# Inverse sums in PSUM, q's softmax by tanh, buffers of three places and new instruction orders in a transformer block

### What is the reference?

```python
# x: 8 batches of 512 tokens, D = 128; 16 heads of width 8, 2 codes per head; fp32
xn = layernorm(x)
# attention
q, k, v = heads(xn @ w_qkv.T)
q = softmax(einsum(q, code) * scale, axis=codes) * scale        # over 2 codes
k_exp = exp(k' - max over tokens of k')                         # k' = einsum(k, code) * scale
kv = cumsum(k_exp x v) / (cumsum(k_exp) + 1e-9)                 # over tokens
attn = einsum(q, kv) @ w_out.T
# feed-forward, each linear with blockwise FP4 (16 wide) rounding of input and weight
ffn = fp4_linear(silu(fp4_linear(xn, w_gate)) * fp4_linear(xn, w_up), w_down)   # 352 wide
out = x + attn + ffn
```

### What was edited?

The sums of exp(k) are inverted alone, in PSUM, with no factor for q's sums. q's softmax over two codes becomes 1 + tanh of plus and minus half the difference, up to a constant factor, which goes into the eviction of o. The floors of the block maxima are a maximum over a pair instead of a tensor_scalar. Ten buffers get a third place (batch modulo 3). Three of the four groups of unread products (3, 2 and 2 of them) go. The last tile to be transformed goes by chunks of 128 columns. All engines' lists have a new order, with other PSUM banks. Three batches (0, 1, 7) have v times exp(k) on VectorE, in both kernels. The list of changes of function table is as long as before.

```diff
-        def q_relu(b, k):
-            nc.scalar.activation(q_rel[:, b % 2, :, 0:QC], qkv_in(k)[:, :, 0:QC], ACT.Relu)
-            return nc.scalar.activation(q_rel[:, b % 2, :, QC:HC], qkv_in(k)[:, :, 0:QC], ACT.Relu, scale=-1.0)
+        def q_tanh(b, k):
+            nc.scalar.activation(q_t[:, b % 3, :, 0:QC], qkv_in(k)[:, :, 0:QC], ACT.Tanh, scale=-0.5)
+            return nc.scalar.activation(q_t[:, b % 3, :, QC:HC], qkv_in(k)[:, :, 0:QC], ACT.Tanh, scale=0.5)
...
-        def q_exp(b, k):
-            return nc.scalar.activation(ps[:, k, EQ:SQ].rearrange("p (j c) -> p j c", j=TILES), q_rel[:, b % 2, :, :], ACT.Exp, scale=-1.0)
...
-        def q_sum(k):
-            return nc.vector.tensor_reduce(q_sums(k), ps[:, k, EQ:SQ].rearrange("p (j c h) -> p j h c", j=TILES, c=CODE), AX.X, ALU.add)
...
-        def denominators(b, k):
-            for c in range(CODE):
-                last = nc.vector.scalar_tensor_tensor(out=den[...][:, :, c, :], in0=kv[:, b % 2, :, KV + c * HEADS:KV + (c + 1) * HEADS],
-                                                      scalar=DEN_EPS, in1=q_sums(k), op0=ALU.add, op1=ALU.mult)
...
+        def sum_log(b):
+            return nc.scalar.activation(den_ln[:, b % 2, :, :], k_sums(b), ACT.Ln, bias=tiny[:, 0:1])
+
+        def sum_guess(b, k):
+            return nc.scalar.activation(inverses(k), den_ln[:, b % 2, :, :], ACT.Exp, scale=-1.0)
+
+        def sum_ratio(b, k):
+            return nc.vector.scalar_tensor_tensor(out=den_p[:, :, :], in0=k_sums(b), scalar=DEN_EPS, in1=inverses(k), op0=ALU.add, op1=ALU.mult)
+
+        def sum_inverse(b, k):
+            return nc.vector.scalar_tensor_tensor(out=inverses(k), in0=den_p[:, :, :], scalar=2.0, in1=inverses(k), op0=ALU.subtract, op1=ALU.mult)
+
+        def q_scaled(b, k):
+            return nc.vector.scalar_tensor_tensor(out=q_n[:, b % 2, :, :], in0=q_t[:, b % 3, :, :], scalar=1.0, in1=inverses(k), op0=ALU.add, op1=ALU.mult)
...
         def x_floor(b):
-            return nc.vector.tensor_scalar(x_max[:, b % 2, :], x_abs[:, :], GRID_MAX * MIN_SCALE, None, op0=ALU.max)
+            return nc.vector.tensor_reduce(x_max[:, b % 3, :], x_abs[:, :, :], AX.X, ALU.max)
```

The head of ScalarE's list, from the second batch's eviction on, without its waits (the same list in both, then in the order of each):

```diff
-            q_relu(1, 0)
-            x_square(1, 7)
-            x_normalised_act(3)
-            x_evict(2, 3)
-            w_evict(0, 2)
-            k_exp(1, 0)
-            x_evict(3, 4)
-            xq_evict(0, 7)
-            w_evict(1, 2)
-            xq_evict(1, 3)
-            q_exp(1, 0)
-            nc.scalar.preload_act_table_set(SILU_SET)
+            x_square(1, 1)
+            x_normalised_act(3)
+            w_evict(0, 0)
+            k_exp(0, 2)
+            xq_evict(0, 7)
+            k_exp(1, 4)
+            nc.scalar.preload_act_table_set(SILU_SET)
```

More of the change, by code:

```diff
@@ L80, in block_kernel @@
         shift = sb("shift", [P, BATCHES, TILES])
[L81 to L86, removed]
+        xn = sb("xn", [P, 3, T])
+        x_abs = sb("x_abs", [P, TILES * XB, 2])
+        xn_t = sb("xn_t", [P, 3, T])
+        x_max = sb("x_max", [P, 3, TILES * XB])
+        x_recip = sb("x_recip", [P, 3, TILES * XB])
+        x_r = sb("x_r", [P, 3, TILES * XB])
         yx = sb("yx", [P, 2, T])
@@ L446, in den_log @@
[L446 to L456, removed]
@@ new lines, in _ @@
+            h_scaled(6, 2, 2).then_inc(yh_done, 1)
+            pool.wait_ge(kexp_done, 7)
+            kv_products(6).then_inc(kvm_done, 1)
+            pool.wait_ge(qh_done, 15)
+            h_dequant(6, 0, 2).then_inc(hq_done, 1)
+            pool.wait_ge(kvm_done, 5)
+            kv_prefix(6, 1).then_inc(prefix1_done, 1)
+            pool.wait_ge(qh_done, 16)
+            h_dequant(6, 2, 2).then_inc(hq_done, 1)
+            pool.wait_ge(prefix1_done, 7)
+            kv_prefix(6, 2).then_inc(prefix2_done, 1)
@@ new lines, in _ @@
+            act.wait_ge(kshift_done, 4)
+            k_exp(3, 4).then_inc(kexp_done, 1)
+            act.wait_ge(xqT_done, 5)
+            xq_evict(4, 3).then_inc(xqev_done, 1)
+            act.wait_ge(denlog_done, 3)
+            sum_guess(2, 1).then_inc(denguess_done, 1)
+            act.wait_ge(h_done, 13)
+            h_square(0, 2, 1, 0).then_inc(sqh_done, 1)
+            act.wait_ge(xnT_done, 5)
+            x_evict(4, 5).then_inc(xnt_done, 1)
+            nc.scalar.preload_act_table_set(SILU_SET)
@@ new lines, in _ @@
+            silu(6, 3, 0).then_inc(silu_done, 1)
+            act.wait_ge(gate_done, 28)
+            silu(6, 2, 5).then_inc(silu_done, 1)
+            act.wait_ge(gate_done, 29)
+            silu(7, 0, 2).then_inc(silu_done, 1)
+            act.wait_ge(yh_done, 12)
+            act.wait_ge(qh_done, 11)
+            act.wait_ge(silu_done, 28)
+            h_square(4, 0, 2, 5).then_inc(sqh_done, 1)
+            act.wait_ge(hqT_done, 15)
+            hq_evict(3, 3, 7).then_inc(hqev_done, 1)
+            silu(7, 2, 0).then_inc(silu_done, 1)
@@ new lines, in _ @@
+            act.wait_ge(qh_done, 14)
+            act.wait_ge(yh_done, 15)
+            h_square(6, 0, 2, 5).then_inc(sqh_done, 1)
+            act.wait_ge(oT_done, 4)
+            o_evict(3, 2).then_inc(ot_done, 1)
+            act.wait_ge(kmax_done, 7)
+            q_tanh(6, 3).then_inc(qtanh_done, 1)
+            v_evict(6, 3).then_inc(vev_done, 1)
+            act.wait_ge(hrec_done, 16)
+            h_rscale(6, 2, 2).then_inc(hr_done, 1)
+            nc.scalar.preload_act_table_set(LOG_SET)
@@ new lines, in _ @@
+            h_square(7, 0, 1, 2).then_inc(sqh_done, 1)
+            act.wait_ge(kvmpsum_done, 3)
+            act.wait_ge(yh_done, 18)
+            h_square(7, 3, 1, 4).then_inc(sqh_done, 1)
+            act.wait_ge(hqT_done, 27)
+            hq_evict(6, 2, 5).then_inc(hqev_done, 1)
+            act.wait_ge(kvtotal_done, 7)
+            sum_log(6).then_inc(denlog_done, 1)
+            hq_evict(6, 0, 7).then_inc(hqev_done, 1)
+            h_rscale(7, 2, 1).then_inc(hr_done, 1)
+            act.wait_ge(denlog_done, 7)
@@ new lines, in _ @@
+            h_product(0, 2, 0).then_inc(h_done, 1)
+            dve.wait_ge(denrec_done, 1)
+            q_scaled(0, 1).then_inc(qn_done, 1)
+            h_product(0, 3, 6).then_inc(h_done, 1)
+            dve.wait_ge(kmaxT_done, 3)
+            k_max_negated(2, 0).then_inc(knegmax_done, 1)
+            dve.wait_ge(h_done, 4)
+            h_max_of(0, 3, 1).then_inc(hmax_done, 1)
+            dve.wait_ge(up_done, 6)
+            h_product(1, 2, 1).then_inc(h_done, 1)
+            kv_total(1, 3).then_inc(kvtotal_done, 1)
@@ L1607, in _ @@
-            denominators(3, 6).then_inc(den_done, 1)
-            dve.wait_ge(yh_done, 8)
-            dve.wait_ge(up_done, 18)
-            h_product(4, 1, 3).then_inc(h_done, 1)
+            h_product(3, 0, 3).then_inc(h_done, 1)
+            h_reciprocal(2, 0, 2).then_inc(hrec_done, 1)
+            dve.wait_ge(xn_done, 7)
+            x_absmax(6).then_inc(xabs_done, 1)
+            dve.wait_ge(sqh_done, 7)
+            h_shift(2, 2, 2, 6).then_inc(sh_done, 1)
+            dve.wait_ge(qkv_done, 5)
@@ new lines, in _ @@
+            dve.wait_ge(kmaxT_done, 7)
+            k_max_negated(6, 0).then_inc(knegmax_done, 1)
+            dve.wait_ge(hmax_done, 16)
+            h_reciprocal(6, 2, 2).then_inc(hrec_done, 1)
+            dve.wait_ge(sqh_done, 15)
+            h_shift(6, 0, 2, 5).then_inc(sh_done, 1)
+            dve.wait_ge(sh_done, 15)
+            h_round(6, 0, 2, 5).then_inc(qh_done, 1)
+            dve.wait_ge(before_done, 5)
+            kv_total(4, 0).then_inc(kvtotal_done, 1)
+            dve.wait_ge(oproj_done, 4)
@@ new lines, in _ @@
+            residual(3, 7).then_inc(resid_done, 1)
+            dve.wait_ge(up_done, 30)
+            h_product(7, 3, 2).then_inc(h_done, 1)
+            dve.wait_ge(sqh_done, 16)
+            h_shift(6, 2, 2, 3).then_inc(sh_done, 1)
+            dve.wait_ge(sh_done, 16)
+            h_round(6, 2, 2, 3).then_inc(qh_done, 1)
+            dve.wait_ge(before_done, 6)
+            kv_total(5, 2).then_inc(kvtotal_done, 1)
+            dve.wait_ge(denguess_done, 5)
+            sum_ratio(4, 0).then_inc(denprod_done, 1)
@@ new lines, in _ @@
+            pe.wait_ge(silu_done, 2)
+            x_transpose(2, 0).then_inc(xnT_done, 1)
+            pe.wait_ge(xqev_done, 2)
+            gate(1, 1, 6).then_inc(gate_done, 1)
+            pe.wait_ge(xnt_done, 3)
+            gate(1, 0, 1).then_inc(gate_done, 1)
+            gate(1, 3, 3).then_inc(gate_done, 1)
+            pe.wait_ge(silu_done, 4)
+            gate(0, 1, 6).then_inc(gate_done, 1)
+            w_transpose(1, 7).then_inc(wT_done, 1)
+            pe.wait_ge(prefix3_done, 1)
+            pe.wait_ge(silu_done, 5)
@@ L1886, in _ @@
+            kv_before(0, 1).then_inc(before_done, 1)
+            pe.wait_ge(wev_done, 2)
+            up(0, 1, 0).then_inc(up_done, 1)
+            up(0, 3, 6).then_inc(up_done, 1)
+            pe.wait_ge(qx_done, 3)
+            up(1, 0, 2).then_inc(up_done, 1)
+            pe.wait_ge(silu_done, 7)
```

(178 more changed lines are left out.)

2012 lines of the change are left out of this document (857 added, 1155 removed).

### What did one profiled run look like?

How to read it: one execution, slowest core, us unless ns; L and a number is a source line. 1 busy time by engine, 2 the same in 40 slices (tenths; PEclk the granted TensorE clock), 3 DMA queues, 4 the chain that set the end, 5 groups by cost and what they waited for, 6 DMA issues and landing times.

```text
span 129.1 us, 2370 instructions
## 1 busy us (share of the span) xinstructions
PE 120.9 (94%) x783; PEld 100.8 (78%) x783; DVE 120.1 (93%) x281; ACT 103.6 (80%) x267; POOL 114.1 (88%) x123
## 2 busy tenths in 40 slices
PE   3996689999999999999999999999999999999990
PEld 3985576856787776798989778777987889999990
DVE  1898999999999999999999999999999999999850
ACT  0599999999999999999988797885948897485340
POOL 5486789959999999999999999999999999999900
PEclk9999999999999999999999999999999999999999
DMA  4997000000000000000200200020020000000045
GB/s 109 263 272 256 0 8 3 0 3 0 0 0 0 0 5 0 0 0 0 86 3 3 81 0 0 5 81 0 0 77 4 5 0 0 0 0 0 0 161 170
DMA packets 4363, 5.14 MB, mean 40 GB/s; under 512 B 576, under 2 KB 2432, under 8 KB 4352
## 3 DMA queue, kind: packets, MB, share of 16 engines
q1 hardware_dynamic: 3264, 4.44, 10.7%
q10 hardware_dynamic: 1088, 0.56, 1.4%
HBM read 2.90 MB, written 2.10 MB: 39 GB/s over the span
## 4 chain that ended last, share of the span: by engine, by line
PE 88%; ACT 6%; DVE 1%; POOL 1%; issue 1%; POOLq 0%; ACTq 0%
PE ps L587 17%; PE ps L511 15%; PE ps L514 15%; PE ps L569 8%; PE ps L378 7%; PE ps L577 5%; PE ps L631 5%; PE ps L423 3%; PE ps L468 3%; PE ps L469 3%; ACT xn L358 2%; PE ps L504 2%; PE ps L400 2%; PE ps L370 2%; ACT xn_t L374 2%
## 5 line engine op out<-in xcount | busy, mean ns | idle before, releaser
L587 PE MATMUL ps<-wd_t,hq_t 128*128 128x128 f32 x192 | 25.2, 275 | 0.0
L587 PEld LDWEIGHTS ps<-wd_t,hq_t 128*128 128x128 f32 x192 | 23.7, 192 | 1.3 <-ACT hq_t L573 0.2
L514 PE MATMUL ps<-wu_t,xq_t 128*128 128x352 f32 x64 | 23.8, 464 | 0.0
L532 POOL TENSOR_TENSOR yh<-h,h_r 128x704 f32<-128x704 f32 (+1 forms) x20 | 22.8, 1142 | 0.2
L511 PE MATMUL ps<-wg_t,xq_t 128*128 128x352 f32 x64 | 22.8, 466 | 0.1
L565 POOL TENSOR_TENSOR hq<-qh,h_max 128x704 f32<-128x704 bf16 (+1 forms) x19 | 21.9, 1161 | 0.5 <-DVE qh L548 0.4
L573 ACT ACTIVATE hq_t<-ps 128x384 f32<-128x384 f32 x32 | 15.1, 486 | 8.1 <-PE ps L569 8.1
L420 POOL TENSOR_TENSOR kv<-kv 128x288 f32<-128x288 f32 x24 | 19.0, 795 | 0.2
L463 POOL TENSOR_TENSOR o_codes<-kv,q_n 128x1024 f32<-128x1024 f32 x8 | 15.7, 1968 | 0.1
L520 DVE TENSOR_TENSOR h<-silu_sb,ps 128x352 f32<-128x352 f32 x32 | 15.8, 497 | 0.0
L523 DVE TENSOR_REDUCE h_max<-h 128x44 f32<-128x748 f32 (+1 forms) x20 | 15.1, 754 | 0.0
(11 more groups left out here) (121 smaller groups left out, 277.3 us busy)
## 6 DMA issues: line engine op xcount, KB each, us to landing
x_all<-x SPq DMA_DIRECT2D x8, 256.0 KB, 4.6
out<-x_all SPq DMA_DIRECT2D x7, 256.0 KB, 2.5
out<-x_all SPq DMA_DIRECT2D x4, 64.0 KB, 2.0
w_raw<-w_down ACTq DMA_DIRECT2D x1, 176.0 KB, 4.0
w_raw<-w_up ACTq DMA_DIRECT2D x1, 128.0 KB, 3.2
w_raw<-w_gate SPq DMA_DIRECT2D x1, 128.0 KB, 3.0
wqk_raw<-w_qkv ACTq DMA_DIRECT2D x1, 128.0 KB, 4.5
wqkv_t<-w_qkv ACTq DMA_DIRECT2D x1, 64.0 KB, 4.1
```

Source lines behind the costliest of these rows:

```text
L514: return nc.tensor.matmul(ps[:, k, 0:FF], xq_t[:, b % 2, t * P:(t + 1) * P], wu_t[:, :], start=True, stop=True)
L532: return nc.gpsimd.tensor_tensor(blocks(yh[:, b % 2, ff_span(t, n)], n * HB), h[:, b % 2, h_span(t, n), 0:BLOCK], spread(h_r[:, b % 2, h_s ...
L587: last = nc.tensor.matmul(ps[:, k, t * P:(t + 1) * P], hq_t[:, b % 2, t, c * P:(c + 1) * P], wd_t[:, c * P:(c + 1) * P], start=(first and ...
```

### How long did it take before?

| | |
|---|---|
| median of 3 runs | 130.65 us (130.49 to 131.22) |
| the profiled execution | 130.78 us, span 129.1 us |
| PE (TensorE matmul) busy | 120.9 us, 94%, x783 |
| DVE (VectorE) busy | 120.1 us, 93%, x281 |
| POOL (GpSimd) busy | 114.1 us, 88%, x123 |
| ACT (ScalarE) busy | 103.6 us, 80%, x267 |
| granted TensorE clock | 1.00 in all slices |

### Faster or slower?

The kernel now needs 0.5% less time.

The changed kernel took 129.77 us (median of 19 runs, 128.97 to 132.85); the kernel before, beside it, 130.47 us (19 runs, 130.00 to 132.26). The ratio is 0.995, 95% interval 0.9926 to 0.9974: faster by 0.65 us (0.5% of 130.47), where 2.05 us were forecast, and above the forecast's centre of 128.6 by 1.2 us, though within its range.

The account below looks back on a forecast made before the run. TensorE was taken to bound the kernel, with VectorE the second limit. From 130.65 us, 0.9 for unread products and 1.1 for an earlier start came off, giving 128.6 us, range 126.5 to 131.0.

Parts of the forecast that it names:

- earlier start of TensorE's unbroken stretch: From 10 to 20 us, ScalarE's eviction of xq goes ahead of some 2 us of its other work; claimed 1.1 us off.
- useful work meanwhile: Work TensorE had done during some 2 us of ScalarE work before the first gate product; part of why only 1.1 us counted.
- The unread products: Two groups in TensorE's stretch, 0.44 and 0.46 us, claimed 0.9 us off; a third, in an early gap, worth nothing.
- VectorE's relief: VectorE's attention chain loses q's code sums and two denominators products a batch, 5.4 us; alone claimed to shorten nothing, giving slack.
- denser start: Start of TensorE's stretch, packed more tightly; claimed to need the slack from 5.4 us less VectorE work.
- The middle and the tail: Middle: TensorE busy all the time from 40 us on; tail: last tile still transposed, evicted and multiplied at the end.
- The strongest way to the other side: In the middle, new orders leave TensorE twenty waits of 0.15 us, less the 2.0, giving 131.7 us; slower had chance 0.13.

### Why the prediction had the direction right and the size wrong

**The outcome and its main cause.** The changed kernel was faster by 0.5% (ratio 0.995, 0.9926 to 0.9974), 0.65 us where 2.05 us were forecast (0.8 us by the runs at full granted clock, called full clock below). The main cause of so small a gain is that the largest term of the forecast, 1.1 us for an earlier start of TensorE's unbroken stretch, came to nothing. The first gate product did start 1.25 us earlier, but TensorE had been idle for only 0.26 us of that time; the transposes that it had done there now come later. With all of the change kept and only the unread products put back, the kernel took 130.39 us beside 130.43 us (ratio 0.9983, 0.9952 to 1.0014). So the new orders and the shorter list of VectorE, without the removal of those products, brought nothing that can be told from zero (0.2 us at full clock).

**The earlier start: forecast 1.1 us, measured nothing.** This is the step that failed. The prediction took the time by which the first gate product moves for the time by which TensorE's stretch moves, and took off too little for the "useful work meanwhile". The first gate product went from 20.10 to 18.85 us. While ScalarE evicted, the old kernel had done 11 transposes one behind the other, from 18.63 to 19.84 us. In the new order 15 transposes (of xq, xn and a weight) stand behind the first gate product, at 20.18, 21.27 and 24.51 us. And ScalarE, busy for 9.56 of 10 us between 10 and 20 us, still owed TensorE the evictions of xn_t and of the up weights and the passes over q and silu; the chain of waits returned to it until 25.74 us. By 24 us TensorE had done 10.74, 11.03 and 11.25 us of useful work in three kernels with the new orders, and 10.96 to 11.26 us in four with the old ones. Moving two evictions of xn_t behind the first gate product in the old kernel brought that product forward by 0.49 us and made the kernel slower by 0.5% (1.0014 to 1.0084). The right term to estimate is the work done by a given time, and that is set by all that ScalarE and VectorE owe TensorE by then, not by which product comes first.

**The unread products: forecast 0.9 us; 0.1 us alone, 0.6 to 0.8 us in the changed kernel.** The prediction priced two groups, 0.44 and 0.46 us, at their full length, because they lay on the chain of waits as TensorE work. Alone this failed: with them taken out of the old kernel it took 130.31 us beside 130.43 us (ratio 0.9991, 0.9967 to 1.0015), and the qkv product behind one of them started at 24.70 us instead of 24.69 us, now after a wait of 0.64 us for silu. A piece on the chain is worth its length only if what follows it is ready. In the changed kernel most of the price was real: put back there, they lay at 34 and 37 us with nothing waiting behind them, and at full clock the kernel took 130.20 us instead of 129.43 us. So this removal is where the gain shows, and it needs the rest of the change beside it. Which part of the rest lets it count, the orders or VectorE's relief, is not settled: in the old orders with a shorter list of VectorE the same removal and that relief together brought 0.5 us at full clock (ratio 0.9957, 0.9918 to 0.9995), and that interval holds the change's ratio too.

**VectorE's relief: "by itself shortens nothing".** Nearly right: with the sums over q's codes left out and the denominators in one operation a batch, in the old orders, VectorE's busy time fell by 1.2 us and the time at full clock by 0.3 us, from four runs. The size of the relief was overstated: 5.4 us came from counts times mean durations, while those groups were busy for 2.1 and 2.7 us, and the whole list of VectorE fell by 3.1 us (120.1 to 117.0); why by less than those groups is open. That the slack is needed fits the runs: with 4.9 us of work added to the changed kernel's VectorE it took 132.7 us, 2% more than the kernel before, and TensorE had idle time again. The "denser start" didn't come: between 24 and 36 us TensorE did 10.90 us of work, where it had done 9.93 us of useful and 0.90 us of unread work.

**The middle and the tail.** That TensorE runs nearly without gaps from 36 us on held: it did 87.30 us of useful work in the 88 us to 124 us before, and 87.78 us after. So only 0.7 us was to be had there in the first place. The strongest way to the other side, many new gaps in the middle, didn't happen. That the direction came out right is in part luck: the gain shows with the term of 0.9 us, whose reason fails when it stands alone, and not with the larger one.

### What carries over to other kernels?

If two engines are both full, a piece of the busier one on the chain of waits can be worth less than its length: look whether what follows it is ready, take it out alone, and also put it back into the changed kernel, as the two can differ (0.1 and 0.6 to 0.8 us here). Judge a new order of the beginning by the work that the bound engine has done at a fixed time, counted from instruction starts and in more than one profile, and not by the start of its first large product. Before crediting such a product with an earlier start, subtract what the engine does in the time before it. When putting back work as a test, check the duration of what was put back before reading the time.

### What did the runs show of the hardware?

In this kernel GpSimd can hold up a VectorE operation with two inputs in SBUF for several of its instructions. A scalar_tensor_tensor of 64 elements per partition with both inputs in SBUF took 209 ns at best, 693 ns at the median and 5,201 ns at worst, beside a GpSimd that was busy for 114.5 us of the span, while the same operation with one input in PSUM had a mean of 205 ns. The one of 5,201 ns began at 105.38 us and ended 0.1 us behind the last of four GpSimd instructions that ran from 105.10 to 110.50 us with hardly a gap (the longest of them 1.97 us); the next one, at 110.50 us, with GpSimd idle, took 209 ns. A sum over the same buffer took 267 to 291 ns in the same kernel. With sixteen such operations and eight sums, 18.1 us of VectorE in all, the kernel took 147.8 us instead of 129.8 us, part of it from a granted clock of 0.95 to 0.98.

The Trainium skill, page "SBUF — State Buffer", section "Who interferes with whom", says that a VectorE instruction with two SBUF inputs contends with a GpSimd instruction that reads SBUF, and that on this chip tensor_reduce never does; the durations above agree with both.

The floor of the block maxima may be a second case: as a tensor_scalar of 32 elements it took 332 ns on average (170 to 774 ns, median 244), as a tensor_reduce of 64 to 32 elements 196 ns (149 to 214 ns, median 199). The same section of the Trainium skill counts tensor_scalar among the operations that can take the port shared with GpSimd; the two means agree with it, but no run here isolates that step.
